# Wv in four contiguous quarters, and a new order for the first two tiles, in a transformer layer on eight cores

## The edit

Wv is stored as four quarters of 256 columns, each with one contiguous row of 2048 numbers per partition, and loaded in two DMAs per quarter (eight per half before). Tiles 0 and 1 are projected quarter by quarter, with the transposes of tile 2 between the quarters; from tile 2 on a half is read as two quarters, in one matmul of 512 columns as before. On ScalarE the transposes of tiles 0 and 1 are copied directly behind the normalising of tile 1, and from then on a tile is normalised ahead of the deviation of the next instead of behind it. On VectorE the bias of tiles 0 to 4 is made right behind the tile's own statistics and not after those of the next tile.

```diff
+EARLY = 5
...
-TR_AT = {0: (0,), 1: (1, 2)}
-TR_AT.update({tt: (tt + 1,) for tt in range(2, TT - 1)})
+TR_AT = {2: (3,)}
+TR_AT.update({tt: (tt + 1,) for tt in range(3, TT - 1)})
...
-    wv_t = nc.dram_tensor("wv", [2, C, 512], F32, kind="ExternalInput")
+    wv_t = nc.dram_tensor("wv", [4, 128, 2048], F32, kind="ExternalInput")
...
+    def wv_half(half, cb):
+
+        return bass.AP(wv, 4096 * half + 256 * cb, [[8192, 128], [2048, 2], [1, 256]])
...
             def value_project(bank, tt, half, cb0, cb1):
                 for cb in range(cb0, cb1):
                     ins = t.matmul(bank, h1t[:, 2048 * cb + 128 * tt:2048 * cb + 128 * tt + 128],
-                                   wv[:, 1024 * cb + 512 * half:1024 * cb + 512 * half + 512],
+                                   wv_half(half, cb), start=(cb == 0), stop=(cb == CC - 1))
+                return ins
+
+            def value_quarter(tt, q):
+
+                for cb in range(CC):
+                    ins = t.matmul(ring4(tt)[:, 256 * q:256 * q + 256], h1t[:, 2048 * cb + 128 * tt:2048 * cb + 128 * tt + 128],
+                                   wv[:, 2048 * q + 256 * cb:2048 * q + 256 * cb + 256],
                                    start=(cb == 0), stop=(cb == CC - 1))
                 return ins
...
-            for tt in range(TT):
+            for j in range(2):
+                first_transpose(j)
+            for q in range(2):
+                if q == 1:
+                    first_transpose(2)
+                for tt in range(2):
+                    if q == 0:
+                        t.wait_ge(s_tev, tt + 1)
+                    if tt == 0:
+                        t.wait_ge(s_wv[q], 2 * 16)
+                    ins = value_quarter(tt, q)
+                    if q == 1:
+                        ins.then_inc(s_vmm, 1)
+            for tt in range(2, TT):
                 for j in TR_AT.get(tt, ()):
                     first_transpose(j)
                 t.wait_ge(s_tev, tt + 1)
-                if tt == 0:
-                    t.wait_ge(s_wv[0], 8 * 16)
                 if tt >= 4:
                     t.wait_ge((s_vev, s_vd)[tt % 2], tt // 2 - 1)
                 value_project(ring4(tt), tt, 0, 0, CC).then_inc(s_vmm, 1)
...
-                            t.wait_ge(s_wv[1], 8 * 16)
+                            t.wait_ge(s_wv[2], 4 * 16)
...
-            deviation(0, 1, s_mv, 1, s_rs)
             for j in range(2):
-                deviation(j + 1, 1, s_mv, j + 2, s_rs)
+                deviation(j, 1, s_mv, j + 1, s_rs)
                 first_norm(j)
+            for j in range(2):
+                first_evacuate(j)
+            for j in range(2, 4):
+                deviation(j, 1, s_mv, j + 1, s_rs)
+                first_norm(j)
 
             def first_row(j):
 
                 first_evacuate(j)
+                if j == 2:
+                    deviation(4, 1, s_mv, 5, s_rs)
+                if j + 2 < TT:
+                    first_norm(j + 2)
                 if j + 3 < TT:
                     deviation(j + 3, 1, s_mv, j + 4, s_rs)
-                if j + 2 < TT:
-                    first_norm(j + 2)
 
             for tt in range(TT):
-                for j in TR_AT.get(tt, ()):
+                for j in TR_AT.get(tt, ()) if tt != 2 else (2, 3):
                     first_row(j)
...
-                if j >= 1:
+                if j < EARLY:
+                    row_shift(j, 1, s_rs, j + 1, s_nb)
+                elif j > EARLY:
                     row_shift(j - 1, 1, s_rs, j, s_nb)
...
-            def load_values(half):
-                for cb in range(CC):
-                    g.dma_start(wv[:, 1024 * cb + 512 * half:1024 * cb + 512 * half + 512],
-                                wv_t[half, 128 * cb:128 * (cb + 1), :]).then_inc(s_wv[half], 16)
-
-            load_values(0)
+            def load_values(q, s_w):
+
+                for part in range(2):
+                    g.dma_start(wv[:, 2048 * q + 1024 * part:2048 * q + 1024 * part + 1024],
+                                wv_t[q, :, 1024 * part:1024 * part + 1024]).then_inc(s_w, 16)
+
+            load_values(0, s_wv[0])
+            load_values(1, s_wv[1])
             load_slice(0, wk, wk_t)
             load_slice(0, wq, wq_t)
             g.memset(bass.AP(vsb, 64, [[16640, 128], [130, 128], [1, 1]]), 1.0).then_inc(s_ones, 1)
             g.wait_ge(s_h1, TT - 1)
-            load_values(1)
+            load_values(2, s_wv[2])
+            load_values(3, s_wv[2])
             load_slice(1, wk, wk_t)
             load_slice(1, wq, wq_t)
...
-    wv = np.ascontiguousarray(np.asarray(L0_attn_Wv, dtype=np.float32).reshape(C, 2, 512).transpose(1, 0, 2))
+    wv = np.ascontiguousarray(np.asarray(L0_attn_Wv, dtype=np.float32).reshape(CC, 128, 4, 256).transpose(2, 1, 0, 3)
+                              .reshape(4, 128, 2048))
```

More of the change, by code:

```diff
@@ L244, in _build_nc @@
         s_xl = [sem(f"s_xl{i}") for i in range(4)]
-        s_wv, s_wqk, s_wo, s_wr, s_wkt, s_wvt = ([sem("s_wv0"), sem("s_wv1")], [sem("s_wqk0"), sem("s_wqk1")], sem("s_wo"), sem("s_wr"),
+        s_wv, s_wqk, s_wo, s_wr, s_wkt, s_wvt = ([sem("s_wv0"), sem("s_wv1"), sem("s_wv2")], [sem("s_wqk0"), sem("s_wqk1")], sem("s_wo"), sem("s_wr"),
                                                  sem("s_wkt"), sem("s_wvt"))
```

## The computation

```python
h = layernorm(x)
q, k, v = split_heads(h @ Wq), split_heads(h @ Wk), split_heads(h @ Wv)
sim = causal(rope(q) @ rope(k).T * 64 ** -0.5)
x = x + merge_heads(softmax(sim) @ v) @ Wo + bo
h = layernorm(x)
hp = shift_by_one_row(h)                     # the row before, zero for row 0
xr, xk = mu_r * h + (1 - mu_r) * hp, mu_k * h + (1 - mu_k) * hp
out = x + sigmoid(xr @ W_r.T) * (relu(xk @ W_k.T) ** 2 @ W_v.T)
```

## Baseline

| | before |
|---|---|
| time, median of 3 runs | 623.97 us (623.81 to 625.8) |
| profiled execution: time / span of the slowest core | 625.05 us / 623.5 us |
| spans of the eight cores | 620.9 to 623.5 us |
| PE busy over the span | 581.7 us (93%) |
| ACT / DVE / POOL busy over the span | 406.0 / 335.0 / 144.0 us |
| PE busy in 0 to 10, 10 to 20, 20 to 30, 30 to 40 us | 0.00, 1.49, 7.98, 9.77 us |
| ACT busy in the same stretches | 1.78, 4.35, 7.46, 8.95 us |
| DMA share in the same stretches | 0.77, 1.05, 0.89, 0.80 |

### One profiled run, no edit

How to read it: one execution, slowest core, us unless ns; L and a number is a source line. 1 busy time by engine, 2 the same in 40 slices (tenths; PEclk the granted TensorE clock), 3 DMA queues, 4 the chain that set the end, 5 groups by cost and what they waited for, 6 DMA issues and landing times.

```text
span 623.5 us, 14370 instructions; the slowest of 8 cores (620.9 to 623.5 us)
## 1 busy us (share of the span) xinstructions
PE 581.7 (93%) x4657; PEld 261.4 (42%) x4744; DVE 335.0 (54%) x645; ACT 406.0 (65%) x486; POOL 144.0 (23%) x227
## 2 busy tenths in 40 slices
PE   0699999999999999999899999999999999999996
PEld 0244444444444444444344444444444444444442
DVE  2467355445454534536354455678985944656106
ACT  2697678788778788777887984477047446451360
POOL 4000521211220311212213111262420802605200
PEclk9999999999999999999999999999999999999999
DMA  8964852141331421433524415961894501501103
GB/s 178 223 192 152 119 79 69 29 84 27 64 58 27 71 51 28 76 48 58 93 53 77 81 40 162 175 158 40 125 151 75 175 29 19 184 2 68 68 0 136
DMA packets 61559, 55.25 MB, mean 89 GB/s; under 512 B 39472, under 2 KB 49712, under 8 KB 61488
## 3 DMA queue, kind: packets, MB, share of 16 engines
q1 hardware_dynamic: 51840, 38.57, 23.1%
q0 software_dynamic: 9216, 14.68, 17.6%
q10 hardware_dynamic: 432, 1.08, 0.6%
HBM read 44.08 MB, written 8.39 MB: 84 GB/s over the span
## 4 chain that ended last, share of the span: by engine, by line
PE 83%; DMA 5%; DVE 4%; issue 4%; ACT 2%; SPq 1%; DVEq 0%; POOL 0%; ACTq 0%; POOLq 0%
PE psP L298 15%; PE psO L359 14%; PE psS L352 13%; PE psS L462 7%; PE psS L478 6%; PE psP L322 6%; PE psO L470 4%; PE psS L470 4%; PE psP L306 4%; DMA ax<-x 4%; PE psO L462 2%; PE psO L478 2%; PE psS L306 2%; PE psS L322 2%; ACT er L564 2%
## 5 line engine op out<-in xcount | busy, mean ns | idle before, releaser
L564 ACT ACTIVATE er<-psS 128x1024 bf16<-128x1024 f32 (+1 forms) x288 | 275.3, 977 | 79.9 <-PE psS L352 54.7
L352 PE MATMUL psS<-qt,kt 64*128 64x512 bf16 (+3 forms) x640 | 109.1, 353 | 6.1 <-ACT er L564 2.0
L873 POOL TENSOR_SCALAR_AFFINE_SELECT em<-er 128x256 bf16<-128x256 bf16 x128 | 53.9, 438 | 260.6 <-ACT er L564 236.7
L359 PE MATMUL psO<-vsb,er 128*128 128x65 bf16 x1920 | 107.0, 194 | 2.7 <-DVE aoi L691 2.7
L359 PEld LDWEIGHTS psO<-vsb,er 128*128 128x128 bf16 x1920 | 77.3, 97 | 50.2 <-issue 46.7
L632 DVE CAST qraw<-psP 128x512 bf16<-128x512 f32 x64 | 44.1, 689 | 72.5 <-PE psP L298 72.4
L352 PEld LDWEIGHTS psS<-qt,kt 64*128 64x128 bf16 x640 | 28.8, 93 | 105.4 <-issue 103.3
L298 PE MATMUL psP<-h1t,wq 128*128 128x512 bf16 x235 | 67.7, 379 | 0.6
L298 PE MATMUL psP<-h1t,wk 128*128 128x512 bf16 x232 | 65.7, 380 | 1.0
L900 POOL TENSOR_TENSOR ax<-ax,vtmp 128x512 f32<-128x512 f32 x24 | 40.2, 1706 | 82.2 <-DVE vtmp L828 82.2
L584 ACT ACTIVATE rsb<-psS 128x512 bf16<-128x512 f32 x24 | 14.3, 596 | 59.6 <-PE psS L462 53.0
(11 more groups left out here) (83 smaller groups left out, 661.3 us busy)
## 6 DMA issues: line engine op xcount, KB each, us to landing
ax<-x SPq DMA_DIRECT2D x16, 512.0 KB, 8.0
swp<-qraw SPq DMA_DIRECT2D x256, 32.0 KB, 1.9
out<-ax SPq DMA_DIRECT2D x16, 512.0 KB, 2.8
xri<-x SPq DMA_DIRECT2D x9, 512.0 KB, 5.3
wvsb<-wv POOLq DMA_DIRECT2D x16, 128.0 KB, 7.6
wk<-wk POOLq DMA_DIRECT2D x8, 256.0 KB, 5.4
wq<-wq POOLq DMA_DIRECT2D x8, 256.0 KB, 5.3
wosb<-wo POOLq DMA_DIRECT2D x8, 256.0 KB, 4.8
```

The source lines that it names most:

```text
L352: ins = t.matmul(psS[n % 2][:, 512 * h + c0:512 * h + c0 + 512 - r0], kt[p % 2][64 * h:64 * h + 64, 128 * J:128 * J + 128], qt[p % 2][64 * ...
L359: return t.matmul(psO[:, 512 * h + 65 * b:512 * h + 65 * b + 65], weights, vsb[:, 1040 * J + 130 * p + 64 * h:1040 * J + 130 * p + 64 * h ...
L564: a.activation(er[n % 4][:, :].rearrange("p (a b) -> p a b", a=2)[:, :, 0:w], psS[n % 2][:, :].rearrange("p (a b) -> p a b", a=2)[:, :, 0: ...
L873: g.affine_select(em[d][:, :].rearrange("p (a b) -> p a b", a=2), er[n % 4][:, :].rearrange("p (a b) -> p a b", a=2)[:, :, c0:c0 + 128], [ ...
```

## Forecast, written ahead of the run

In the first 60 us, x tile arrival and ScalarE's order of work were taken to bound the kernel, not TensorE. ScalarE's 1.2 us plus 0 to 1 us of DMA relief made about 1.5 us: 622.4 us, range 620.5 to 624.4.

## Timing with the edit

About level: a run takes 0.38% more time than it did.

| | before | after |
|---|---|---|
| time, median of 12 runs each | 623.97 us | 626.35 us (626.01 to 627.82) |
| ratio after / before | | 1.0038 (95% interval 1.0031 to 1.0045) |
| profiled execution: time / span of the slowest core | 625.05 / 623.5 us | 626.22 / 624.6 us |
| spans of the eight cores | 620.9 to 623.5 us | 621.2 to 624.6 us |

Slower by 0.38%, about 2.4 us, where 1.5 us less was forecast.

What follows compares the result with a forecast made beforehand.

Steps and rivals of the forecast that it cites:

- The step on DMA relief: GpSimd queue, first 60 us: fewer, longer packets for the same 1.57 MB free under 1 us; x lands about as before.
- The step on ScalarE's order: ScalarE, first stage: norm 5 ahead of the wait for tile 6 brings tile 4's copy and tile 12's load 1.2 us earlier.
- The rival named in the prediction: Larger Wv packets delay x, tile 6 some 2 us later, TensorE stays slow: about 625 us; any slowdown was given 0.10.
- the slow pace: TensorE in the first stage, within the rival: its broken start keeps it at 3.21 us for eight matmuls.

## Review

### Why the prediction was wrong

(An x tile "lands" when VectorE starts on its statistics; "first scores" is the first matmul of attention, the end of the first stage. Both are means over the eight cores of one profiled execution.)

**The main cause: each transfer of Wv reads rows that lie 8 KB apart.** The change stores a quarter of Wv with one row of 8 KB per partition, and loads it in two halves, so each transfer reads 4 KB, skips 4 KB, and so on. With the same kernel, the same transfers in length and number, but each half stored as a block of its own, the ratio to the kernel before falls from 1.0038 (1.0031 to 1.0045) to 1.0002 (0.9989 to 1.0015): of the 2.4 us, 0.1 are left, within the noise. Pieces of 2 KB show the same thing: 8 KB apart 1.0064 (1.0052 to 1.0076), side by side 1.0012 (0.9999 to 1.0025). And the new storage with the old order of work took 1.0057 (1.0036 to 1.0077); in its profiled execution, of 626.90 us, no core lost clock in the first stage. The way through the kernel is the DMA engines: with the rows apart, the queue of Wv (and the first pieces of Wk and Wq) holds them for 42.8% of the first 28 us instead of 38.3% on one core of each (means of eight: 41.3 and 38.2), x comes in at 3.21 MB instead of 3.87, and x tile 4 lands at 24.90 us instead of 23.42 (23.18 before the change). The first stage runs on x tiles, so it ends later: first scores at 71.65 us instead of 70.99 (70.72 before). Why rows apart cost more engine time, no run here shows. Rows apart and rows side by side never ran in one group of runs, but each against the kernel before on its own chip; five kernels with rows apart, the changed one among them, took 1.0034 or more, five with rows side by side 1.0013 or less.

**The step on DMA relief failed.** The prediction said that fewer, longer packets with the same bytes would free under 1 us and that x would land about when it did. The count fell from 1440 to 864 packets; the engines' time for them over the first 28 us went from 40.6% to 41.3% (means of eight cores). Without the gaps it does fall, to 38.2%, but even then x tile 4 lands no earlier (23.42 us). The term was put at 0 to +1 us and was about -1.7 us at tile 4. Bytes and packets were counted, the address pattern on the memory's side was not.

**The step on ScalarE's order failed too, from a misreading of the diff.** The prediction took 1.2 us off, its main term, because the normalising of tile 5 now stands ahead of the wait for tile 6. It does on ScalarE. But its bias is made on VectorE, and there the change puts the bias early only for tiles 0 to 4; tile 5's is made behind tile 6's statistics. On core 0 ScalarE sat idle for 1.24 us until that bias was there and normalised tile 5 at 32.43 us, later than the 31.71 us of before. From the start of the last step of tile 6's statistics to the copy of tile 4 the time went from 2.76 us (on five of eight cores before; 3.17 to 4.00 on the others) to 2.50 us (all cores after): 0.26 us on those five and 0.55 on the mean of eight, not 1.24. And the early biases have a price that the prediction left out: VectorE waits 0.79 us for ScalarE's 1/deviation ahead of each. With short pieces side by side, x tile 5 had landed at 24.75 us by the record of its load, as before the change, and its statistics began at 25.71 instead of 24.91. What that costs at the end was not measured, and a kernel that makes tile 5's bias early was not tried.

**What is left of the order's gain meets a new cost, TensorE's clock.** Before, TensorE starts its first long stretch of work near 19 us; the full clock is granted from 22.2 to 24.8 us on and stays. Now it works from 9 to 11 us on with pauses, and on five of eight cores of the changed kernel the granted clock falls to half again in the first stage: on core 0 of the changed kernel the eight matmuls of tile 3 took 3.51 us instead of 1.89. In the three kernels with the new order, rows that lie side by side and no added matmuls (24 cores), 14 cores had such a stretch ending after 26 us. Cores go in pairs (0 and 1, 2 and 3, ...), of which one gets its first x tile earlier than the other. The first scores of the 14 came at 71.11 us on the earlier core of a pair and 71.57 on the later one, those of the other ten at 70.19 and 70.81; before the change they came at 70.32 and 71.12. So a core that keeps its clock gains 0.1 to 0.3 us by the new order, one that loses it is 0.5 to 0.8 us behind, and the time is that of the slowest of eight. That is a comparison of cores, not an edit: with useless matmuls in the pauses and rows side by side the clock was held on seven cores of eight in the profiled execution, the eighth was the slowest, and the time stayed at 1.0008 (0.9998 to 1.0017) of the kernel before. Of its twelve executions the four in which every core kept a mean clock of 0.998 or above had a median of 624.62 us, against 624.82 before the change. So with the clock kept, and those matmuls in it, the order was worth about 0.2 us, and the clock alone does not explain why 1.2 us did not come. The Trainium skill, "TensorE: Matmul & The Clock Gate", section "HAM oscillation — how this bites in real kernels", tells of a like case: bursts of matmuls with waits on DMA between them throttle the array again, each time. The trace agrees in part: core 0 got 0.66 of the clock in 30 to 35 us behind a stretch in which TensorE was busy for 3.08 of 5 us, but its pauses there (1.25 and 1.03 us) were waits for ScalarE, and on other cores the clock stayed.

**The rival named in the prediction had the direction and part of the reason.** It said that longer Wv packets would take a bigger share from x, tile 6 would land some 2 us later, the slow pace would last, and the time would be 625 us. Tile 6 landed 1.5 us later, the slow pace came back on core 0, the time was 626.35 us. But length was not the main reason: with long packets from contiguous blocks tile 6 lands at 28.45 us (28.27 before), and with short ones 8 KB apart at 30.84. The Trainium skill, "DMA: Bandwidth & Descriptors", section "Queues, rings and completion order", says that an engine takes turns between queues packet by packet, a packet there being a group of the rows that the profile counts. By that rule longer rows would hold x back; the trace agrees for tile 3 (18.73 us with long contiguous transfers against 17.03 with short contiguous ones, though the long ones are also issued faster), and by tile 4 it is 23.42 against 23.22.

**One suspicion that fell.** In the new order with rows side by side two DMA issues on ScalarE stand behind a short operation and leave it idle ahead of tile 5's copy (1.20 us on core 0 of the changed kernel). Moving them behind a normalising brought that copy from 36.00 to 35.26 us and tile 12's landing from 48.77 to 47.95, and the time was no better (1.0013, 1.0001 to 1.0025).

**What stays open.** In the single profiled executions the first scores of the later core of each pair (0, 2, 4 and 6) move more than its end does, by 0.6 to 1.2 us: core 2 is 1.11 us later at the first scores and 0.1 us earlier at its end. Where that time is won back was not followed. The weight of the findings rests on the ratios.

### What to carry to other kernels

When a weight is stored anew for "contiguous rows", look at what one transfer reads, not at the tensor: split a long row over two transfers and each of them has gaps; give each transfer a block of its own. When an operation is moved ahead on one engine, follow all its inputs to the engines that make them, since a bias left behind holds it in the old place, and a bias moved ahead makes its own engine wait. Early work in small pieces in front of a wait gains nothing by itself, and here, where the granted clock fell again on 14 of 24 cores behind the broken stretches and on none before the change, it can cost; with a metric of the slowest core, a cost that hits some cores is paid in full.

### What the hardware showed beyond expectation

- Rows 8 KB apart in device memory cost the queue 48.1% against 42.1% of the engines' time in the first 28 us (2 KB pieces, core 0 of either run) and 42.8% against 38.3% (4 KB pieces, one core of each run). A row of 2 KB took 146 ns against 118 (mean of eight cores). The Trainium skill, "DMA: Bandwidth & Descriptors", section "Latency and other measured facts", has 207 GB/s at a row pitch of 512 KiB, near its full rate of 214, and 164 at 2 MiB, for another copy (rows of 16 KiB between device tensors); here a pitch of 8 KB already cost, with rows of 2 and 4 KB beside other traffic.
- Two 5 us stretches of core 0 with 0.66 of the full clock, with full clock between them, and other cores of the same program with none: whether a core falls back differs from core to core in one execution.
- In the two profiled executions before and after, the cores of each pair (0 and 1, 2 and 3, ...) get tile 0 at different times, about 4.8 to 5.0 us and 6.3 to 6.9 us, and the pair's later core reaches the first scores 0.8 us later before the change (71.12 against 70.32 us) and 1.8 us later after it (72.56 against 70.73). What the cores of a pair share was not tested.
